# Forty adjacency tiles of a graph layer loaded four at a time instead of two at a time

## The edit

Tiles 8 to 47 are grouped into ten loads of four tiles. Each partition's row of such a load is 20,000 bytes and lies contiguous in the adjacency input, which the host packs in the order of the loads; before, a pair's row was 10,000 bytes. The load code, the ring of 12 units and everything that the engines compute stay. A load of four is issued when the four units it overwrites are free, and all its tiles are released by one semaphore.

```diff
-LOADS = [(t,) for t in range(2)] + [(t, t + 1) for t in range(2, TILES - 18, 2)]
+QUADS = range(8, 48, 4)
+LOADS = [(t,) for t in range(2)] + [(t, t + 1) for t in range(2, QUADS.start, 2)]
+LOADS += [(t, t + 1, t + 2, t + 3) for t in QUADS]
+LOADS += [(t, t + 1) for t in range(QUADS.stop, TILES - 18, 2)]
 LOADS += [(i,) for i in range(TILES - 18, N_PIECES)]
```

## The program it belongs to

```python
def reference(x, adj, item_feat, W_item, b_item, W_user, b_user):   # x 10000x128, adj 10000x10000, f32
    h = relu(layernorm(x, axis=-1))
    items = item_feat @ W_item.T + b_item
    users = h @ W_user.T + b_user
    return x + relu(adj @ items + users)
```

## Baseline

| what | value |
|---|---|
| profiled execution, its own time | 183.34 us |
| span of the slowest core; of all cores | 181.6 us; 179.2 to 181.6 us |
| TensorE / VectorE / ScalarE busy | 94% / 77% / 62% of the span |
| DMA share and rate, 60 to 80 us (pairs) | 1.01, 341 GB/s |
| DMA share and rate, 100 to 120 us (pairs) | 1.00, 339 GB/s |
| DMA share and rate, 140 to 160 us (single tiles) | 1.00, 339 GB/s |
| TensorE busy, 20 to 40, 40 to 60, 60 to 170 us | 18.65 of 20, 19.49 of 20, all |
| ScalarE's waits for adjacency loads | 45.5 us in 38 waits |
| TensorE's waits for ScalarE's copy | 4.7 us in 3 waits |

### Profiler output for the unedited kernel

One profiled execution on the slowest core, in us unless ns is written; L12 is line 12 of the kernel. 1 busy time (PEld: TensorE's weight loads), 2 busy tenths in 40 slices (PEclk: granted clock), 3 DMA queues, 4 the chain that ended last, 5 costly groups with the idle time before them and its releaser, 6 DMA issues.

```text
span 181.6 us, 2409 instructions; the slowest of 8 cores (179.2 to 181.6 us)
## 1 busy us (share of the span) xinstructions
PE 170.1 (94%) x899; PEld 142.9 (79%) x899; DVE 139.3 (77%) x136; ACT 111.9 (62%) x113; POOL 0.2 (0%) x4
## 2 busy tenths in 40 slices
PE   6549599999999999999999999999999999999993
PEld 4538498897777887788888888888888888888882
DVE  3375397876799669628969979698888997988591
ACT  3081589746973765664756565666767676687730
POOL 0000000000000000000000000000000000000000
PEclk9987969999999999699999999999999999999999
DMA  6999999999999999999999999999999999999812
GB/s 188 240 324 319 326 346 333 328 330 343 336 336 334 339 331 338 349 342 328 346 322 321 332 351 343 321 354 333 342 327 294 359 347 331 327 334 316 283 60 83
DMA packets 10123, 56.90 MB, mean 313 GB/s; under 512 B 1136, under 2 KB 1648, under 8 KB 6400
## 3 DMA queue, kind: packets, MB, share of 16 engines
q1 hardware_dynamic: 10112, 56.76, 94.1%
HBM read 56.11 MB, written 0.64 MB: 313 GB/s over the span
## 4 chain that ended last, share of the span: by engine, by line
PE 83%; DMA 8%; ACT 2%; SPq 2%; DVE 2%; issue 1%; ACTq 0%
PE sums L448 71%; PE h_ps L441 9%; DMA a_ring<-adj_blocks 8%; ACT high_ring L316 2%; PE sums L512 1%; DVE low_ring L374 1%; PE sums L517 1%; SPq L285 1%; PE aux L478 1%; SPq L275 1%; DVE h_low L366 0%; SPq L289 0%; SPq L288 0%; DVE xo L383 0%; SPq L287 0%
## 5 line engine op out<-in xcount | busy, mean ns | idle before, releaser
L374 DVE TENSOR_TENSOR low_ring<-a_ring,high_ring 128x1250 fp32r<-128x1250 f32 (+3 forms) x81 | 111.2, 1407 | 20.1 <-ACT high_ring L316 19.7
L316 ACT ACTIVATE high_ring<-a_ring 128x1250 fp32r<-128x1250 f32 (+3 forms) x81 | 94.6, 1205 | 46.2 <-DMA a_ring<-adj_blocks 45.5
L448 PE MATMUL sums<-high_ring,h_high 128*128 128x512 f32 (+1 forms) x234 | 61.0, 367 | 4.7 <-ACT high_ring L316 4.7
L448 PE MATMUL sums<-low_ring,h_high 128*128 128x512 f32 (+1 forms) x234 | 59.6, 363 | 0.3 <-DVE low_ring L374 0.3
L448 PE MATMUL sums<-high_ring,h_low 128*128 128x512 f32 (+1 forms) x234 | 59.2, 360 | 0.0
L448 PEld LDWEIGHTS sums<-high_ring,h_high 128*128 128x128 f32 x234 | 39.4, 194 | 12.1 <-issue 5.9
L448 PEld LDWEIGHTS sums<-low_ring,h_high 128*128 128x128 f32 x234 | 39.1, 194 | 8.6 <-DVE low_ring L374 1.6
L448 PEld LDWEIGHTS sums<-high_ring,h_low 128*128 128x128 f32 x234 | 39.0, 193 | 7.2
L359 DVE TENSOR_TENSOR h_sum<-h_ps,first 128x768 f32<-128x768 f32 x13 | 12.4, 954 | 10.2 <-PE h_ps L441 10.1
L441 PE MATMUL h_ps<-first,item_ring 128*128 128x128 f32 x144 | 19.2, 287 | 0.0
L441 PEld LDWEIGHTS h_ps<-first,item_ring 128*128 128x128 f32 x144 | 18.2, 203 | 0.6
(11 more groups left out here) (24 smaller groups left out, 19.4 us busy)
## 6 DMA issues: line engine op xcount, KB each, us to landing
a_ring<-adj_blocks SPq DMA_DIRECT2D x29, 1250.0 KB, 19.5
a_ring<-adj_blocks SPq DMA_DIRECT2D x14, 625.0 KB, 9.1
item_ring<-item_groups SPq DMA_DIRECT2D x12, 384.0 KB, 19.8
a_ring<-adj_blocks SPq DMA_DIRECT2D x6, 512.0 KB, 6.7
xr<-x_rows SPq DMA_DIRECT2D x1, 640.0 KB, 6.1
first<-first_cols SPq DMA_DIRECT2D x1, 512.0 KB, 3.8
out<-xo SPq DMA_DIRECT2D x2, 256.0 KB, 2.1
a_ring<-adj_blocks SPq DMA_DIRECT2D x1, 339.0 KB, 5.9
```

The costliest lines, as they stand in the source:

```text
L316: nc.scalar.activation(ring(high_ring, HIGH_UNITS, i), raw(i), ACT.Copy).then_inc(high_done, 1)
L374: nc.vector.tensor_tensor(ring(low_ring, LOW_UNITS, i), raw(i), ring(high_ring, HIGH_UNITS, i).bitcast(F32), ALU.subtract).then_inc(low_do ...
L448: return nc.tensor.matmul(sums[b][:, 0:WIDTHS[b]], weights[:, at:at + HID], moving[:, lo:hi], start=start, stop=stop)
```

## Timing with the edit

Change in run time: +2.6%.

The changed kernel takes 187.72 us (median of four runs, 187.55 to 188.04) against 183.25 us of the kernel before in the same comparison (median of four runs): ratio 1.0255, 95% interval 1.0236 to 1.0275. It is slower by 4.5 us; forecast were 185.2 us and a range that ended at 187.0. The profiled execution took 187.78 us, its slowest core 186.0 us.

The account below looks back on a forecast made before the run. TensorE was taken to bound the kernel from about 50 us to the end, with the transfers full too. Sum: 183.3 + 2.3 (stall at tile 8) - 0.4 (hidden) = 185.2 us, range 183.2 to 187.0.

Parts of the forecast that it names:

- the forecast's way to a faster kernel: Run of 27 TensorE products, slowed to 6.95 us instead of 5.17 before: the 1.8 us loss does not recur; faster 0.12.
- TensorE sets the end, and nothing behind the stall gives the delay back: From about 50 us to the end: unbroken TensorE work bounds the kernel, with no idle time to absorb a delay.
- Longer rows bring nothing: Transfers: loads of one and two tiles both ran at 339 GB/s, so nothing is expected from still longer rows.
- The first tile waits for the fourth, a stall of 2.3 us: At tile 8: load lands near 36.5 us, ScalarE's 1.24 us copy follows, TensorE starts near 37.9 instead of 35.60.
- 0.4 us hidden behind the waits up to tile 14: Up to tile 14: TensorE waited for VectorE's 1.46 us remainder anyway, so 0.4 us of the stall is hidden.
- the forecast's faster case: Waits up to tile 14 hide 0.9 us more and the 1.8 us clock loss does not recur: 182.5 us; faster 0.12.
- The clock left out of the sum: In the new stall at tile 8: a falling clock would add about as much as the 1.8 us, not summed.
- Later loads of four cost nothing since TensorE is already late: Loads after tiles 8 to 11: they land roughly when delayed TensorE asks; the 1.9 us delay covers a 1 us stall.
- the place that the forecast had named: A later load of four near 114 us: would stall by about 1 us, but the delay of 1.9 us covers it.

## Review

### Why the prediction missed, and in which step

**The main cause.** A load raises its semaphore once, so the first tile of a load of four can be used only when the fourth has landed. At tile 8 the transfers were just far enough ahead for pairs: before, ScalarE copied tile 8 from 33.47 us and TensorE began it at 35.60 without a wait, while two other cores already waited 0.3 us there; now the copy begins at 37.87 on the slowest core. TensorE stood still for 3.23 us there (3.0 to 3.9 us on all eight cores), and its clock was low for the work that followed. With only tiles 8 to 11 loaded four at a time, and all later ones in pairs, the kernel still took 188.53 us against 185.57 of the kernel before on that chip. With the rows back at 10,000 bytes but the joint release kept it took 187.94 us, against 187.69 of the changed kernel beside it.

**The sum on the slowest cores.** Tile 8 starts 39.26 - 35.60 = 3.66 us later; it takes 3.51 - 1.72 = 1.79 us more, and the six products of the next items' h behind it 2.46 - 1.34 = 1.12 us more. That is 6.57 us by tile 9. About 0.5 of the 1.79 us would be there at the full clock too: with the stall filled, tile 8 took 2.24 us, as VectorE's remainder comes later after such a late copy. A later run of 27 products, slowed to 6.95 us before, takes 5.37 now and gives 1.58 us back. That the slowing would not recur was the forecast's way to a faster kernel; on the slowest core it came true by luck, as the same run was slowed on four of the other seven. The remaining 4.99 us are the shift of the last VectorE step, from 178.48 to 183.47 us. The span grew by 4.4 us, as what follows that step took 2.5 us instead of 3.1.

**TensorE sets the end, and nothing behind the stall gives the delay back: right.** The chain of waits is unbroken TensorE work from 58 us on, its last 135 products take 25.91 us before and after, and from 60 to 180 us TensorE is busy without a break on all eight cores.

**Longer rows bring nothing: right.** The transfers moved 331 to 340 GB/s between 60 and 100 us, as with pairs.

**The first tile waits for the fourth, a stall of 2.3 us: right in kind, too small.** Forecast was a landing at 36.5 us and a start of tile 8 at 37.9; on the slowest core ScalarE could begin the copy at 37.87, and TensorE the tile at 39.26. So the term was 3.66 us between the slowest cores. Of the 1.36 us by which the start came later than forecast, 1.13 us were there before any load of four had landed: on that core the pair of tiles 2 and 3 was copied at 21.07 us, against 19.94 on the core that the forecast was read from. On all eight cores tile 8 starts at 34.3 to 35.6 us before (mean 35.0) and at 37.4 to 39.3 after (mean 38.2), 3.2 us later. The core that the forecast was read from was the last of its eight to begin tile 8, so the stall read from it alone came out small.

**0.4 us hidden behind the waits up to tile 14: wrong.** From the start of tile 9 to the h products ahead of tile 15 it takes 51.38 - 38.66 = 12.72 us before and 57.96 - 45.24 = 12.72 us after. The steps in this stretch wait for one another (a transpose, ScalarE's copy of it, the next tile), so they moved as a block and hid nothing, neither the 0.4 us of the sum nor the 0.9 us more that the forecast's faster case wanted.

**The clock left out of the sum: the step that put the time outside the range.** A clock that falls in the stall was named as a risk and given no time in the sum. It fell on all eight cores: from 36 to 48 us the granted clock was 0.72 or 0.86, where it had been 1.00. With the stall filled by twelve products that feed nothing, it was 1.00 on all eight and the kernel took 186.42 us instead of 187.69: 1.27 us of the 3.92 us lost on that chip. The other 2.65 us stay with the clock held up, and the late data is what is left to explain them; the sum had 1.9 us for that. Alone, they would have lain inside the range, which reached 3.7 us above the kernel before. The Trainium skill, page "TensorE: Matmul & The Clock Gate", Part 1, has two states of this clock, half and full, the half being where the array is without recent work. The trace agrees: tile 8 took 3.51 us against 1.72, a factor of 2.04, right behind 3.23 us of idle time.

**Later loads of four cost nothing since TensorE is already late: right.** With tiles 8 to 15 in pairs again and the rest left at four, TensorE waited 1.02 us at tile 16 and 1.87 us at tile 44, the place that the forecast had named, and the kernel took 0.85% more than the kernel before. In the changed kernel TensorE waits at neither place: these waits are the ones that the first delay hides.

The Trainium skill, page "DMA: Bandwidth & Descriptors", section "Why a DMA increments its semaphore by 16 and not by 1", says that only the full count means that all the data has landed, and that a partial count doesn't tell which bytes have. The traces agree as far as they go: tile 8 was copied at 37.87 us, and the three tiles behind it needed no further wait for data.

### What to carry to other kernels

When the transfers are full and the consumer follows a few tiles behind, the size of a load is paid in waiting for its first tile: size loads by how far ahead the data is at the place of their first use, not by the length of a row. Look at the earliest load first, because a stall there is passed on to the end by an engine that never idles again, and it can hide what later loads would cost. Where a stall falls on TensorE, count the slow products behind it too, read from rows of the same products at either clock.

### What the runs showed that was not expected

What the fallen clock costs varies between cores: tile 8 and the h products behind it took 4.8 to 6.0 us on the cores of the changed kernel's two profiles, against 3.58 with the stall filled. On the slowest core of the first profile that is 2.4 us more, on the slowest core of the second 1.2. The 1.27 us by which the filled stall shortened the kernel lies near the lower of the two.

Another fall has no stall in front of it. Between 74 and 85 us, right after the tail products, a run of 27 products takes about 6.95 instead of 5.37 us on some cores: one of eight in the trace of before, four of eight after, and two of eight in the second chip's trace with the stall filled. TensorE was busy throughout, and the kernel before has the fall without the stall, so the stall is not needed for it; what causes it was not tried. The stall may make it more frequent. In the five traces with the stall left open it came on 18 of 40 cores, in the two with it filled on 5 of 16, and in the two without it (the kernel before, and tiles 8 to 15 in pairs) on 2 of 16. It never came on the 14 cores whose clock was 0.72 from 36 to 48 us.

The kernel before itself took 183.25, 185.57 and 183.77 us in the three comparisons. The changed kernel itself came to ratios of 1.0255 and 1.0217 in two of them, so a difference of 0.4 per cent between ratios of different comparisons says nothing of a cause.
